# An eight-head graph attention layer as a four-stage pipeline, with its destination scores and edge values computed in another way

## The chip, the cores and the metric

One core of a Trainium2 chip runs the whole program. The metric is device time in microseconds (us) of one execution; the lower, the better. An engine is called by its short name: PE (TensorE) multiplies matrices, with PEld for its weight loads, DVE is VectorE, ACT is ScalarE, POOL is GpSimd and SP is SyncE, which here only starts transfers.

## What is computed

The reference runs seven message-passing layers over one graph of 3125 nodes with 256 features and 53125 edges, sorted by destination. The change is in the first layer, an attention layer with 8 heads of 32 features:

```python
h = (x @ W.T).reshape(n, H, D)                       # H = 8, D = 32
h_src = h[src]; h_dst = h[dst]
alpha = einsum('ehd,hd->eh', h_src, a_src) + einsum('ehd,hd->eh', h_dst, a_dst)
enc = relu(edge_attr @ edge_W.T + edge_b).reshape(-1, H, D)
alpha = alpha + sum(enc * h_dst, axis=-1)
alpha = where(alpha >= 0, alpha, 0.2 * alpha)
ex = exp(alpha - segment_max(alpha, dst)[dst])
out = segment_sum(h_src * ex[..., None], dst) / segment_sum(ex, dst)   # attn written out
```

Four layers that only sum neighbours' rows follow, and then two attention layers with 4 heads, without edge values.

## The kernel before

**Tiles and groups.** The edges are padded to 416 tiles of 128 and worked off in 52 groups of 8 tiles. For each layer a table of node rows lies in DRAM: 272 numbers a node in layer 0 (256 values, 8 source scores, 8 destination scores), 256 in the sum layers, 264 in layers 5 and 6. Before each layer `node_pe`, `node_act` and `node_dve` make the next table from the last result, in 5 chunks, which SP stores (`store_tables`, L369); layer 0's table is made at the start.

**Gathers.** POOL fetches one table row for each edge with indirect DMAs of 128 rows. Every layer has 8 of them a group for the source rows (L1377). Layer 0 has 8 more, for the destination rows (L1367).

**A group of layer 0** (`edge_pe`, `edge_act`, `edge_dve`). SP loads destination numbers, segment marks and edge attributes (L1291 to L1294). PE multiplies the attributes (4 rows, float32) by `w_edge` (L470). DVE takes the relu and multiplies by the gathered destination rows (L919), sums each head's 32 products (L924), adds the scores (L927, L954) and builds the tables of penalties (L940 to L947). The segment maxima go back and forth: PE turns the scores (L482), DVE scans both ways (L964, L965), PE takes the ends (L486, L487), DVE carries them over the tiles (L972 to L980), PE spreads the carries (L492), DVE takes the maxima (L983 to L990), PE turns back (L495), and ACT takes the exponentials (L725, L727). DVE weighs the source rows tile by tile (L905), and PE sums them by a one-hot matrix (L404, L408), whose distances ACT computes (L717, L721). DVE adds the window to `acc` (L842). The source rows have 2 buffers. One engine's step holds the whole of this for one group; only the edge products of half a group are drawn forward.

**A group of layers 5 and 6** (`gat_pe`, `gat_act`, `gat_dve`) has 4 row buffers and another order: while PE sums group g (L577), the chain of maxima for group g + 1 runs between the pieces of the sum, weights are applied in place, half a group at a time (L1057), and one-hot matrices alternate between two places. The penalties were computed once, at the start, into DRAM, and SP loads them with four other transfers a group (L1280 to L1288). The destination scores come from PE, by a product of a transposed one-hot matrix (L1012) with a few node rows (L541).

**Start.** SP starts 25 loads; DVE then computes the penalties and positions (up to L1458), which SP writes to DRAM (L1263 to L1268) and awaits before it stores any table.

Of the kernel before, what the change touches and what calls it, by code (L numbers as in the profile page):

```python
# [33 lines left out]
P = 128  # L34
# [13 lines left out]
T = 8  # L48
# [11 lines left out]
LOADS = 25  # L60
# [4 lines left out]
SEG_LOADS = {0: 48, 5: 80, 6: 80}  # L65
SUM_BUFS = 4
ROW_BUFS = [2 if k[0] == "gat_edge" else SUM_BUFS for k in LAYERS]
# [11 lines left out]
def gnn_program(nc, a, out, stop):  # L79
    last_stage = NL - 1 if stop is None else stop  # L80
    ctx = ExitStack()
    with ctx:
# [20 lines left out]
        w_edge = sb("w_edge", [4, D])  # L103
# [21 lines left out]
        onehot = rows[:, 2 * T * TW:2 * T * TW + T * P].rearrange("p (t n) -> p t n", t=T)  # L125
        prod = rows[:, 2 * T * TW + T * P:2 * T * TW + T * P + 4 * D].rearrange("p (t d) -> p t d", t=4)
        msg = rows[:, 4 * T * TW - T * D:4 * T * TW].rearrange("p (t d) -> p t d", t=T)
        drows_all = sb("drows", [P, 2 * 4 * TW])
        drows = drows_all[:, :].rearrange("p (h t w) -> p h t w", h=2, t=4)
        high_row = drows_all[:, 0:2 * T * P].rearrange("p (h e) -> p h e", h=2)  # L130
# [4 lines left out]
        perm = sb("perm", [32, 2, 4, SLOTS])  # L135
        attr_all = sb("attr", [P, 2 * T * P])
        attr = attr_all[0:4, :].rearrange("p (h e) -> p h e", h=2)
# [8 lines left out]
        al2 = sb("al2", [P, 64])  # L146
        al3 = sb("al3", [P, 64])
        dseg = sb("dseg", [64, 2, P + 2], I32)
        marks = sb("marks", [1, 2, 2 * 8 * SLOTS], I32)
        pens = sb("pens", [64, 2, PENS])  # L150
        pen = pens[:, 0, 0:P + 1]
        pen_first = pens[:, 0, P + 1:2 * P + 1]
        pen_last = pens[:, 0, 2 * P + 1:3 * P + 1]
        pen_row = sb("pen_row", [1, 2 * 8 * SLOTS])
        fwd = sb("fwd", [64, P])
        bwd = sb("bwd", [64, P])
        segmax = sb("segmax", [64, P])
        shifted = sb("shifted", [64, P])
        edge_row = sb("edge_row", [1, 2 * 8 * SLOTS])
        carry_row = sb("carry_row", [1, 2 * 8 * SLOTS])  # L160
        carry_th = sb("carry_th", [1, 2, 64])
        rescale = sb("rescale", [8, 1])
        rescale_e = sb("rescale_e", [8, 1])
        resc_f = [sb(f"resc_f{p}", [P, FC]) for p in range(2)]
        resc_h = [sb(f"resc_h{p}", [8, 1]) for p in range(2)]
        ex8 = sb("ex8", [P, 2, T, 9])
        ex4 = sb("ex4", [P, 2, T, 4])
# [6 lines left out]
        in_tile = rT[0:NG, 0, T * P:2 * T * P]  # L174
        seg_of_tile = rT[0:TQ, 1, 0:4 * (P + 2)].bitcast(I32).rearrange("p (j w) -> p j w", j=4)
# [5 lines left out]
        enc_ps = [ps[:, p, 0:2 * D].rearrange("p (t d) -> p t d", t=2) for p in range(2)]  # L181
        sum_ps = [[ps[:, 2 + 2 * b + f, 0:P] for f in range(FC)] for b in range(2)]
        sums_ps = [ps[:, 2 + 2 * b:4 + 2 * b, 0:P] for b in range(2)]
        den_ps = ps[0:9, 4, 0:P]
        alT_ps = ps[0:64, 5, 0:P]
        carry_ps = ps[0:64, 5, P:P + 2]
        edge_ps = ps[0:1, 5, 192:320]
        back_ps = ps[:, 5, 320:384]
        resc_ps = ps[:, 5, 384:384 + FC]
        resch_ps = ps[0:8, 5, 388:389]  # L190
        ex_ps = [ps[:, 6 + p, 0:64] for p in range(2)]
        er_ps = ps[:, 4, 0:4 * T]
        gat_resc_ps = ps[:, 0, 0:FC]
        gat_resch_ps = ps[0:4, 0, 4:5]
        gat_ps = [ps[:, 2 + b, 0:D] for b in range(2)]
        gat_den_ps = [ps[0:4, 2 + b, D:D + P] for b in range(2)]

        node_ps = [ps[:, 6 + b, 0:D] for b in range(2)]
        gat_node_ps = [ps[:, 6 + b, 0:D + 4] for b in range(2)]

# [4 lines left out]
        scores = {l: nc.dram_tensor(f"scores{l}", (NPAD + P, 4 * PARTS), BF16, kind="Internal").ap() for l in (5, 6)}  # L205
        near_rows = nc.dram_tensor("near_rows", (TILES, P * 4 * PARTS), BF16, kind="Internal").ap()
        in_tiles = nc.dram_tensor("in_tiles", (NG, T * P), F32, kind="Internal").ap()
        pen_ends = nc.dram_tensor("pen_ends", (2, TILES), F32, kind="Internal").ap()
# [7 lines left out]
        dst_landed = [sem("dst_landed0"), sem("dst_landed1")]  # L216
        rows_free = sem("rows_free")
        drows_free = sem("drows_free")
# [12 lines left out]
        enc_free = sem("enc_free")  # L231
# [26 lines left out]
        act_step = sem("act_step")  # L258
# [58 lines left out]
        def group_loop(eng, step, done=lambda: None, per=None, chain=None):  # L317

            step(0, 0, 0, True)
            if chain:  # L320
                chain.flat()
            with eng.Fori(0, NG // 2 - 1) as i:
                if chain:
                    chain.enter(i, 2 * per)
                step(2 * i + 1, i, 1, False)
# [4 lines left out]
            if chain:  # L330
                chain.flat()
# [1215 lines left out]
```

## Time and profile before

| | us |
|---|---|
| median of 3 runs | 5516.0 (5514.89 to 5521.12) |
| the profiled execution, whole | 5509.97 |
| its span, from first to last instruction | 5508.2 |
| layer 0, from its first gather to the last sum added | 91.5 to 1169.8 |
| layers 5 and 6, their edge loops | about 3990 to 4550 and 4750 to 5330 |

Busy time is given for each engine; engines overlap, so that busy times of several can each be near the span. A releaser ("<-") is what ended an engine's idle time; "issue" means that nothing in the profile explains it. PEclk is the clock granted to TensorE, as a share of 2.4 GHz. A float32 product of PE stands in the trace as two records.

### The profile page before, as it was taken

Reading aid. Unit: us, or ns where it says so; the run is one execution under the profiler, and the core shown is the slowest. Engines: PE = TensorE matmul, PEld = TensorE weight load, DVE = VectorE, ACT = ScalarE, POOL = GpSimd, SP = SyncE. Lnnn points to the kernel's source line nnn. Section 1 sums busy time; section 2 is a strip of 40 time slices with the busy share of each in tenths; the row PEclk is TensorE's granted clock in tenths of the full one; section 3 lists DMA queues with packets and bytes.
Section 4 is the critical chain, followed back from the end, with each engine's and each line's share of the span. In section 5 each row is a group of like instructions: output and inputs, shape, how many; then the busy total and the mean of one; then the engine's idle time right before and its main releaser. Section 6 shows DMA issues by size and latency. Waiting matters only on the chain.

```text
span 5508.2 us, 66855 instructions
## 1 busy us (share of the span) xinstructions
PE 3667.2 (67%) x16350; PEld 2688.7 (49%) x16351; DVE 2261.4 (41%) x6651; ACT 1017.7 (18%) x2763; POOL 3377.8 (61%) x3409
## 2 busy tenths in 40 slices
PE   4777787776665656656666555565577776577764
PEld 3666666654444444444444434444355554455543
DVE  2666666643222222222212332222255555555554
ACT  1222222222000110001000110000243332334322
POOL 2777777720777557773777217774277772777740
PEclk8666666666778787778777667777677776778765
DMA  3433333310333233332333113332255551555520
GB/s 124 113 112 112 111 113 112 113 44 30 105 104 105 82 96 104 104 105 75 105 104 104 45 34 105 104 105 68 75 144 139 142 142 53 150 145 146 146 80 19
DMA packets 332933, 553.52 MB, mean 100 GB/s; under 512 B 175666, under 2 KB 211562, under 8 KB 332306
## 3 DMA queue, kind: packets, MB, share of 16 engines
q0 software_dynamic: 160384, 449.20, 28.5%
q1 hardware_dynamic: 172386, 102.66, 6.9%
q14 instruction: 123, 1.01, 0.1%
q8 instruction: 40, 0.66, 0.1%
HBM read 521.42 MB, written 30.20 MB: 100 GB/s over the span
## 4 chain that ended last, share of the span: by engine, by line
POOL 45%; issue 19%; PE 17%; DVE 11%; DMA 5%; ACT 2%; DVEq 2%; SPq 0%; POOLq 0%; ACTq 0%
POOL rows L1377 41%; PE ps L701 3%; POOL drows L1367 3%; PE ps L577 2%; PE ps L688 2%; DMA rows<-table,src_idx 2%; PE ps L470 2%; PE ps L666 2%; PE ps L672 2%; DMA drows<-table,dst_idx 1%; DVE rows L905 1%; PE ps L650 1%; PE ps L678 1%; DVE rows L1057 1%; DVE inv L1158 1%
## 5 line engine op out<-in xcount | busy, mean ns | idle before, releaser
L1377 POOL DMA_INDIRECT rows<-table,src_idx x2912 | 2958.5, 1016 | 1446.6 <-issue 871.3
L414 PE MATMUL ps<-rows,attr 128*128 128x256 f32 x3328 | 1180.9, 532 | 772.5 <-DMA rows<-table,src_idx 493.7
L414 PEld LDWEIGHTS ps<-rows,attr 128*128 128x128 f32 x3328 | 904.0, 278 | 1016.1 <-DVE attr L833 591.7
L842 DVE TENSOR_TENSOR acc<-acc,ps 128x256 f32 x260 | 108.7, 418 | 1520.2 <-PE ps L421 1520.2
L1367 POOL DMA_INDIRECT drows<-table,dst_idx x416 | 394.9, 949 | 210.2 <-issue 117.4
L775 ACT ACTIVATE rows<-ps 128x256 f32<-128x256 f32 x208 | 79.9, 384 | 2061.6 <-PE ps L414 2061.6
L833 DVE TENSOR_SCALAR attr<-iota,local 128x128 f32<-128x128 f32 x1664 | 354.0, 302 | 199.9 <-issue 183.9
L470 PE MATMUL ps<-w_edge,attr 4*128 4x256 f32 x832 | 304.9, 525 | 82.3 <-DVEq L923 74.8
L577 PE MATMUL ps<-rows,attr 128*128 128x260 f32 x832 | 315.9, 531 | 33.3 <-DVE rows L1057 33.3
L577 PE MATMUL ps<-rows,w_roots 128*128 128x260 f32 x832 | 311.6, 525 | 27.6 <-DVE rows L1057 27.4
L404 PE MATMUL ps<-rows 128*128 128x128 f32 x1664 | 309.4, 371 | 0.0
L404 PEld LDWEIGHTS ps<-rows 128*128 128x128 f32 x1664 | 299.5, 283 | 1.3
L470 PEld LDWEIGHTS ps<-w_edge,attr 4*128 4x128 f32 x832 | 204.5, 258 | 142.9 <-DVEq L923 83.8
L1057 DVE TENSOR_TENSOR rows<-rows 128x1024 f32<-128x1024 f32 x208 | 250.3, 1203 | 2.4 <-ACT rows L752 1.3
L577 PEld LDWEIGHTS ps<-rows,attr 128*128 128x128 f32 x832 | 202.5, 261 | 88.6 <-DVE rows L1057 39.2
L577 PEld LDWEIGHTS ps<-rows,w_roots 128*128 128x128 f32 x832 | 200.8, 259 | 84.3 <-DVE rows L1057 37.7
L701 PE MATMUL ps<-w_table,rows 128*128 128x256 f32 (+2 forms) x700 | 193.9, 441 | 60.6 <-DVE rows L1182 36.5
L717 ACT ACTIVATE rows<-iota,local 128x128 f32<-128x128 f32 x416 | 127.1, 388 | 485.5 <-DVEq L879 485.5
L701 PEld LDWEIGHTS ps<-w_table,rows 128*128 128x128 f32 x700 | 152.7, 223 | 93.9 <-DVE rows L1182 37.5
L919 DVE SCALAR_TENSOR_TENSOR rows<-ps,drows 128x512 f32<-128x512 f32 x208 | 133.0, 678 | 70.9 <-DMA drows<-table,dst_idx 70.9
L905 DVE TENSOR_TENSOR rows<-rows,ps 128x256 f32<-128x256 f32 x416 | 142.5, 415 | 46.3 <-ACT ps L727 46.3
L1345 POOL CAST split<-rows 128x20 bf16<-128x20 f32 x10 | 2.0, 201 | 256.3 <-ACT rows L822 256.3
(213 smaller groups left out, 4237.9 us busy)
## 6 DMA issues: line engine op xcount, KB each, us to landing
drows<-in_tiles SPq DMA_DIRECT2D x104, 512.0 KB
rows<-table,src_idx POOLq DMA_INDIRECT x2912
table<-rows SPq DMA_DIRECT2D x20, 640.0 KB, 3.3
drows<-table,dst_idx POOLq DMA_INDIRECT x416, 2.8
table<-rows SPq DMA_DIRECT2D x10, 660.0 KB, 3.4
pens<-pen_rows SPq DMA_DIRECT2D x104, 48.1 KB
table<-rows SPq DMA_DIRECT2D x5, 680.0 KB, 3.4
gat_pen_row<-pen_ends SPq DMA_DIRECT2D x208, 0.1 KB
```

The costliest lines, as they stand in the source:

```text
L404: ins = mm(sum_ps[par % 2 if kind == "sum" else 0][f], lhs[:, f * P:(f + 1) * P], hot, start=k == 0, stop=k == T - 1)
L414: ins = mm(node_ps[par % 2], sum_hot[:, par % 2, k, :], src_rows(l, par)[:, k, 0:D], start=k == 0, stop=k == T - 1)
L470: ins = mm(enc_ps[q][:, j, :], attr[:, par, k * P:(k + 1) * P], w_edge[:, :], start=True, stop=True)
L577: ins = mm(gat_node_ps[par], gat_hot[par][:, k, :], src_rows(l, b)[:, k, 0:D + H], start=k == 0, stop=k == T - 1)
L701: ins = mm(ps[:, b, 0:w], x[:, f, k * P:(k + 1) * P], w_table[s + 1][:, f, 0:w], start=f == 0, stop=f == 1)
L717: ins = nc.scalar.activation(onehot[:, k, :], iota[:, 0:P], ACT.Abs, scale=-1.0, bias=local[:, bass.ds(g * T + k, 1)])
L833: return V.tensor_scalar(hot, iota[:, 0:P] if w is None else iota[:, bass.ds(w * P, P)], local[:, bass.ds(g * T + k, 1)], None, ALU.is_equal)
L905: V.tensor_tensor(msg[:, k, :].rearrange("p (h d) -> p h d", h=H), src_rows(l, par)[:, k, 0:D].rearrange("p (h d) -> p h d", h=H), ex_ps[p ...
L919: products.append(ch.done(V.scalar_tensor_tensor(prod[:, 2 * q:2 * q + 2, :], enc_ps[q], 0.0, drows[:, hf, 2 * q:2 * q + 2, 0:D], ALU.max, ...
L1057: V.tensor_tensor(x[:, :, 0:D].rearrange("p t (h d) -> p t h d", h=H), x[:, :, 0:D].rearrange("p t (h d) -> p t h d", h=H), x[:, :, D:D + ...
L1367: pool.indirect_dma_start(drows[:, k // 4, k % 4, :], None, tables[l][:, :], bass.IndirectOffsetOnAxis(ap=dst_idx[:, g * T + k:g * T + k + ...
L1377: pool.indirect_dma_start(src_rows(l, par)[:, k, :], None, tables[l][:, :], bass.IndirectOffsetOnAxis(ap=src_idx[:, g * T + k:g * T + k + ...
```

## The change

In layer 0 alone, but for two details of layers 5 and 6 (`edges` of `gat_pe` takes two products with one row more instead of four, and the product that only copied `rescale_e` is gone):

- POOL's 8 gathers of destination rows are gone. SP loads for each tile 128 consecutive table rows (`spans`), from the tile's first destination on, at an address that it reads from `tile_base` by a register. DVE makes a transposed one-hot matrix of 128x1024 float32 (`turned_hots`) from numbers that SP loads, and PE multiplies the two (`spread`): 8 products of 272 columns, 2 tiles at a time into one place in PSUM.
- The table's row is laid out anew: 8 source scores, then for each head its destination score and its 32 values. The edge values get a 1 in the score's place, so that one product and one sum over 33 give score and edge part together.
- The edge values come from one bfloat16 product of 36 rows a tile (attributes and weights split in three parts each, at the start; attributes over DRAM) instead of one of 4 rows in float32. ACT takes the relu into SBUF, and DVE multiplies and sums, in four quarters.
- The order is that of layers 5 and 6, one stage longer: in step g, DVE weighs group g, maxima are found for g + 1, edge products are made for g + 2 and one-hots for g + 3. Source rows have 4 buffers. The sums have 8 products of 272 columns a group and three transposes, instead of 16 products of 128 columns and 8 small ones.
- The penalties come from DRAM as in layers 5 and 6; DVE's lines L940 to L947 and two copies (L972, L973) are gone.
- At the start, DVE splits 128x1664 attributes and the weights, SP writes 12 more pieces to DRAM, and awaits them.

```diff
+def encode(m, j, h, q):                       # PE, quarter q of group m
+    if not (q == 0 and isinstance(m, int) and m == 0):
+        pe.wait_ge(enc_copied, 4 * m + q)
+    for i in range(2):
+        ins = mm(enc_ps[:, i, :], attr[:, par, k * P:(k + 1) * P], w_enc[:, :], start=True, stop=True)
+def spread(m, j, h, q):
+    pe.wait_ge(span_landed[q], 32 * (m + 1))
+    if not (q == 0 and isinstance(m, int) and m == 0):
+        pe.wait_ge(prod_ready, 4 * m + q)
+    for i in range(2):
+        ins = mm(ps[:, i, 0:TW], edge_turned[:, par, k, :], spans[:, k, :], start=True, stop=True)
...
+def step(g, h, j):                            # PE; n = g + 1, m = g + 2
+    encode(*of_m, 0)
+    spread(*of_m, 0)
+    encode(*of_m, 1)
+    sums(g, j, 0, range(0, 4))
+    turn_scores(n)
+    spread(*of_m, 1)
+    encode(*of_m, 2)
+    edges(n)
+    spread(*of_m, 2)
+    encode(*of_m, 3)
+    carries(n)
+    sums(g, j, 1, range(4, 6))
+    sum_tiles(j % 2, j, range(6, 8)).then_inc(node_ready, 1)
+    spread(*of_m, 3)
+    turn_back(n)
+    turn_sums(g, j)
+    rescales(n, j + 1)
...
+def step(g, h, j):                            # DVE
+    messages(g, j, 0)
+    turned_hots(m + 1, *of_x)
+    add_group(g - 1, (j - 1) % 2)
+    products(m, 0)
+    edge_scores(n, *of_n)
+    messages(g, j, 1)
+    reductions(m, 0)
+    scans(n, *of_n)
+    products(m, 1)
+    carry(n, of_n[0] % 2)
+    reductions(m, 1)
+    products(m, 2)
+    maxima(n, of_n[0] % 2)
+    reductions(m, 2)
+    rescale_node(g, j % 2)
+    products(m, 3)
+    reductions(m, 3)
...
+def edge_tables(x, h, par):                   # SP
+    sp.dma_start(high_row[:, par, :], in_tiles[bass.ds(x, 1), :].partition_broadcast(P)).then_inc(high_landed[par], 16)
+    sp.wait_ge(enc_ready, 4 * x - 4)
+    sp.dma_start(attr[:, par, :], attr_parts[:, bass.ds(x * T * P, T * P)]).then_inc(attr_landed[par], 16)
+    for q in range(4):
+        sp.wait_ge(h_ready, 4 * x + q - 3)
+        for k in (2 * q, 2 * q + 1):
+            node = sp.value_load(tile_base[0:1, bass.ds(x * T + k, 1)], min_val=0, max_val=NPAD - P)
+            sp.dma_start(spans[:, k, :], tables[0][bass.ds(node, P), :]).then_inc(span_landed[q], 16)
+    sp.wait_ge(seg_free, x + 1)
+    # then the penalties: one transfer to pens, two to edge_pen_row
...
-                if kind == "gat_edge":
-                        for k in range(T):
-                            pool.indirect_dma_start(
-                                drows[:, k // 4, k % 4, :], None, tables[l][:, :],
-                                bass.IndirectOffsetOnAxis(ap=dst_idx[:, g * T + k:g * T + k + 1], axis=0)
-                                ).then_inc(dst_landed[k // 4], 16)
```

## Rows read from the trace of the kernel before

**Rows 1.** The page: the span, the last-ending chain by engine, a group, an issue.
```profile
span 5508.2 us, 66855 instructions
...
POOL 45%; issue 19%; PE 17%; DVE 11%; DMA 5%; ACT 2%; DVEq 2%; SPq 0%; POOLq 0%; ACTq 0%
...
L775 ACT ACTIVATE rows<-ps 128x256 f32<-128x256 f32 x208 | 79.9, 384 | 2061.6 <-PE ps L414 2061.6
...
table<-rows SPq DMA_DIRECT2D x20, 640.0 KB, 3.3
```
**Rows 2.** Busy time by stretch: the middles of layer 0 and of layer 5.
```profile
core 0: us, PE busy (x) PEld busy (x) DVE busy (x) ACT busy (x) POOL busy (x), PEclk, DMA share, GB/s
300.00:1000.00 700.00, 552.60 (x2736) 446.78 (x2737) 478.33 (x1581) 150.55 (x484) 532.34 (x551) 0.67 0.39 112
4050.00:4500.00 450.00, 350.99 (x2349) 241.82 (x2349) 254.70 (x748) 171.04 (x529) 358.54 (x301) 0.76 0.53 141
```
**Rows 3.** Groups by line, 300 to 1000 us: busy, mean ns | idle before, releaser.
```profile
L1377 POOL DMA_INDIRECT rows<-table,src_idx x275 | 271.6, 988 | 83.8 <-issue 83.8
L1367 POOL DMA_INDIRECT drows<-table,dst_idx x276 | 261.7, 948 | 84.1 <-issue 78.3 <-DVEq L929 5.8
...
L470 PE MATMUL ps<-w_edge,attr 4*128 4x256 f32 x552 | 200.6, 522 | 51.7 <-DVEq L923 51.5
...
L919 DVE SCALAR_TENSOR_TENSOR rows<-ps,drows 128x512 f32<-128x512 f32 x138 | 88.2, 678 | 44.8 <-DMA drows<-table,dst_idx 44.8
L924 DVE TENSOR_REDUCE al<-rows 128x16 f32<-128x512 f32 x138 | 87.1, 670 | 0.0
```
**Rows 4.** The timeline of layer 0, from 562 us: PE's edge products, twice.
```profile
562.24 1.99 PE L470 MATMUL ps<-w_edge,attr 4*128 4x256 f32 x8
...
567.05 3.78 PE L470 MATMUL ps<-w_edge,attr 4*128 4x256 f32 x8 [2.03 <-DVEq L923]
```
**Rows 5.** Groups by line, 4050 to 4500 us, in layer 5.
```profile
L1377 POOL DMA_INDIRECT rows<-table,src_idx x301 | 359.1, 1193 | 91.8 <-issue 89.0 <-DVEq L1101 2.7
...
L1057 DVE TENSOR_TENSOR rows<-rows 128x1024 f32<-128x1024 f32 x76 | 91.4, 1203 | 0.0
...
L1012 DVE TENSOR_SCALAR attr<-drows,rank 128x1024 bf16<-128x1024 f32 x37 | 27.2, 734 | 0.0
```
**Rows 6.** The timeline of layer 5, 4226 to 4234 us: PE and one gather.
```profile
4226.91 1.15 PE L577 MATMUL ps<-rows,attr 128*128 128x260 f32 x4
...
4233.12 3.83 PE L577 MATMUL ps<-rows,w_roots 128*128 128x260 f32 x8 [0.67 <-DVE rows L1057]
...
4234.18 2.43 POOL L1377 DMA_INDIRECT rows<-table,src_idx  x1 [0.30 <-issue]
```
**Rows 7.** Instructions of lines 846, 1280, 1284, 1291: ns min/median/max, first and last start.
```profile
L846 DVEq TENSOR_LOAD <-base x52: 300/307/551, 128.7 to 1162.1; - x52
...
L1280 SPq DMA_DIRECT2D pens<-pen_rows x104: 727/739/825, 3973.8 to 5291.3; - x104
...
L1284 SPq DMA_DIRECT2D gat_pen_row<-pen_ends x208: 580/603/633, 3974.7 to 5292.7; - x104
...
L1291 SPq DMA_DIRECT2D dseg<-in_dst_seg x52: 480/486/577, 90.8 to 1111.2; - x52
```
**Rows 8.** The timeline of the start, 0 to 135 us.
```profile
40.43 1.28 ACT L785 ACT_TABLE_LOAD   x1 [40.43 <-DVE w_table L1470]
...
50.41 37.11 SPq L375 DMA_DIRECT2D table<-rows  x5
...
91.47 1.11 POOL L1367 DMA_INDIRECT drows<-table,dst_idx  x1 [83.65 <-DMA table<-rows]
```
**Rows 9.** Line 905, first start; then the timeline of layer 0's end.
```profile
L905 DVE TENSOR_TENSOR rows<-rows,ps x416: 414/415/422, 125.8 to 1161.6; 128x256 f32<-128x256 f32 x139
...
1159.24 2.74 DVE L905 TENSOR_TENSOR rows<-rows,ps 128x256 f32<-128x256 f32 x8 [0.89 <-ACT ps L727]
...
1169.41 0.40 DVE L842 TENSOR_TENSOR acc<-acc,ps 128x256 f32 x1
```

More of the change, by code:

```diff
@@ L631, in gat_pe @@
             spread_scores(1, 1, 0)
-            rescales(0)
+            rescales(0, 0)
             gat_loop(pe, step)
@@ new lines, in step @@
+            def step(g, h, j):
+                n = None if is_last(g) else g + 1
+                m = None if n is None or is_last(n) else n + 1
+                b = (j + 1) % SUM_BUFS
+                if m is not None:
+                    encoded(m, 0)
+                    encoded(m, 1)
+                if n is not None:
+                    hot(n, b % 2, 0)
+                if m is not None:
+                    encoded(m, 2)
+                if n is not None:
+                    hot(n, b % 2, 1)
+                if m is not None:
+                    encoded(m, 3)
+                node_sums_out(g, j)
+                if n is not None:
+                    weights(n, b)
+                    rescales(n, b)
@@ L734, in gat_act @@
+            act.wait_ge(aside, ASIDE)
+            nc.scalar.activation(enc.rearrange("p b t (h d) -> p (b t h) d", h=H)[:, :, 0:1], unit[:, :].unsqueeze(2).broadcast_to([P, 4 * H, 1]), ACT.Copy)
+            for q in range(4):
+                encoded(0, q)
+            hot(0, 0, 0)
+            hot(0, 0, 1)
+            for q in range(4):
+                encoded(1, q)
+            weights(0, 0)
+            rescales(0, 0)
+            gat_loop(act, step)
         def gat_act(act, l):
@@ new lines, in edge_dve @@
+            edge_row = edge_perm[TH:TH + 1, :, :, :]
+            V.memset(fwd[TH:TH + 1, :], 1.0)
+            V.memset(bwd[TH:TH + 1, :], 1.0)
+            ch.then(V.memset(edge_row, 0.0))
+            ch.then(V.memset(edge_row[:, 0, :, 0:1], -BIG))
+            ch.then(V.memset(edge_row[:, 1, :, T:SLOTS], -BIG))
+            turned_hots(0, 0, 0)
+            for q in range(4):
+                products(0, q)
+                reductions(0, q)
+            turned_hots(1, 1, 0)
+            turned_hots(2, 2, 0)
@@ L1503, in lay_out @@
     seg = np.stack([dst_p[t * P:t * P + P + 2] for t in range(TILES)])
-    ends, starts = dst_p[0::P][:TILES + 1], dst_p[1::P][:TILES + 1]
     o["dst_seg"] = seg
-    o["dst_seg8"] = np.repeat(seg, 8, axis=0)
-    o["dst_mark8"] = np.stack([np.concatenate([np.tile(m[g * T:g * T + T + 1], 8) for m in (ends, starts)]) for g in range(NG)])
     attr = np.asarray(edge_attr_3)
```

824 lines of the change are left out of this document (463 added, 361 removed).

## The prediction

> **What bounds the kernel now.** I read the page first, for the chain that ended last: POOL holds 45% of it and "issue" 19% [rows 1]. Then the groups by line, over the middle of layer 0. A gather takes 0.988 us for source rows and 0.948 for destination rows, and some 0.30 us of issue lies ahead of each (83.8 us over 275, 84.1 over 276) [rows 3]. Sixteen make 8 x 1.288 + 8 x 1.253 = 20.3 us a group. Against this stands the period: DVE's weighting of source rows starts at 125.8 us for the first group and at 1159.2 for the last, so (1159.2 - 125.8) / 51 = 20.26 us [rows 9]. POOL alone accounts for layer 0's pace; the reader is to see that nothing is left over. The other engines, by stretch: 276 destination gathers are 34.5 groups in 700 us, so that PE is busy 552.6 / 34.5 = 16.0 us a group, DVE 13.9, ACT 4.4 [rows 2, 3]. That is the floor under any gain from POOL: PE is only 4 us behind.
>
> Layer 5 is POOL's too: 301 gathers are 37.6 groups in 450 us, or 11.96 us a group, and 8 x (1.193 + 0.305) = 11.98 [rows 2, 5]. The change takes nothing from POOL there, so that the shorter `edges` and `rescales` of PE are costed at nothing, covered by the gathers; PE is busy 9.3 us of the 12. Uncovered they might give at most some 0.3 us for each of 104 groups. The sum layers are untouched. So everything is decided in layer 0 and at the start.
>
> **POOL after the change.** Half of the gathers go. The rest take 8 x 1.288 = 10.3 us by layer 0's rows, or 12.0 by layer 5's, where they are longer (1.193 us on average, one of 2.43 while DVE weighs rows in SBUF) [rows 5, 6]. The new order has the same weighting in SBUF, so I take 12.0. POOL is no longer the pace at either end, if the others need more. With 4 row buffers instead of 2 its waits are covered.
>
> **DVE after it.** Its loop is that of layer 5 with edge products. Layer 5 costs 254.7 / 37.6 = 6.8 us a group [rows 2]. Added are four products and four sums of 528 numbers; the rows of 512 took 0.678 and 0.670 us, so 4 x (0.70 + 0.69) = 5.6 [rows 3]. Twice as many (tile, head) rows cost little, since the scans run along the 128 edges; 0.3 us for the carries. That is 12.7. The one-hots are written in float32 instead of bfloat16: 0.73 us if nothing changes, up to 1.20 if they cost what 1024 float32 numbers cost in a product of two tiles [rows 5]; I take the lower, as the same instruction. Two node numbers are read into registers a group, 0.31 us each and their arithmetic [rows 7]; some of that shows as idle. DVE: 13.3 us, up to 13.8.
>
> **PE after it.** Before, a group took 8 x 256 + 16 x 128 + 8 x 128 = 5120 float32 columns. After, it takes 8 x 272 for `spread` and 8 x 272 for the sums, 384 for transposes, and 8 x 256 bfloat16 columns. The trace has no such bfloat16 product; it lies between a quarter of a float32 one and the whole. I take the quarter, one pass for four: 4352 + 384 + 512 = 5248. The same work, then, so 16.4 us at the clock of before, and up to 21 if bfloat16 saved nothing. But what decides is the clock. The same eight records of edge products took 1.99 us once and 3.78 us once, the latter after 2.03 us without work [rows 4]: that is 1.94 and 3.69 ns a column, TensorE at 2.4 and 1.2 GHz. With 16.0 - 5120 x 2.83 ns (200.6 us / 34.5 groups / 2048 columns) = 1.5 us for small products [rows 2, 3], PE needs 5248 x 1.94 ns + 1.5 = 11.7 us a group at the full clock, and 20.9 at the half. Layer 0 ran at a mean granted clock of 0.67, layer 5 at 0.76 [rows 2]. In layer 5 the sum runs fast at 4226.9 us and slow again at 4233.1, with only small products in the 5 us between [rows 6]. In the new order no such stretch is left: edge products and `spread` lie between all steps of the chain, and the longest sparse piece is turning back, exponentials and rescaling, under 2 us. So I expect a clock above layer 5's, three quarters of the work at full rate: 14.0 us a group.
>
> **SP after it.** This is what the change adds that looks free and is not. Each of 8 tiles needs a register read (0.307 us on DVE, with the address arithmetic around it, I estimate, 0.75 from start to end) and a transfer whose issue took 0.486 us for 64 rows with a register address; I take 0.42 + 0.1 of address work [rows 7]. That is 8 x 1.3 = 10.4. The penalties take 0.74 + 2 x 0.60, with their gaps 2.5; the row numbers and attributes 0.9; the waits 0.4. Sum 14.2 us. If a span costs as much to issue as the penalties (0.739 us), one takes 1.7, and SP 17.4. Nothing is queued behind SP but its own next transfers. `spans` has one buffer, so that SP starts a quarter's load when PE has used it, and PE waits for it one group later; that slack of a period hides the latency, not the issue time.
>
> **ACT** has 4 relus of 512 numbers a group more, at most twice the 0.384 us of 256 [rows 1], 3.1 us, to 4.4: hidden.
>
> **The pace.** DVE 13.3, PE 14.0, SP 14.2, POOL 12.0. None is far ahead, and they hand over to each other: `spread` waits for the product of the quarter before, the carries for the sums. I take 14.2 for the longest and 0.8 for handovers: 15.0 us a group. Both ends: 13.3, if only DVE counts, and 17.4, if SP does.
>
> **The start.** DVE's split of the attributes comes ahead of everything: 2 subtractions and 3 copies of 1664 columns. By 1.203 us for 1024 [rows 5] the subtractions are 1.95 each, the copies 1.2 to 1.95. With the weights it makes 9 us. More loads: 5. So ACT starts at 54 instead of 40.4 us, and the first store would be due at 64 instead of 50.4 [rows 8]. SP must by then have written and awaited 12 more pieces, 3.8 MB; at 640 KB in 3.3 us [rows 1] that takes 20 us from about 47, and ends near 70. The first gather moves from 91.5 to 111.5: 20 us, between 10 and 30. Then the fill: SP loads two whole groups (28 us) and PE and DVE work them off, where before the first weighting came at 125.8. I put it 34 us after the first gather, at 145.5, 19.7 us later than before. At the end the last two steps have no edge products: 8 us less after the last weighting than the 10.6 of before [rows 9].
>
> **The sum.** 19.7 - 8 + 51 x (15.0 - 20.26) = -257 us. The span is 5508.2 us [rows 1], in an execution of 5509.97; the median of the runs is 5516.0, 0.1% more. The gain is taken from the median: 5516 - 257 = 5259. A pace of 20.03 would give nothing.
>
> **Rivals.**
> (1) PE keeps the full clock and SP issues faster than I think; then DVE is the bound, 13.3 us a group: 5516 + 11.7 - 355 = 5173. For it: the dense order. Against it: SP's sum. The Trainium skill, "TensorE: Matmul & The Clock Gate", What's actually happening, says that half rate is the default state and sustained activity releases it; by that rule this rival is the likely one, as far as PE goes. The rows agree that a sparse stretch precedes the slow products [rows 4, 6].
> (2) PE runs as in layer 0 before: 16.4 us of work and 0.6 of waiting, 17.0 a group: 5516 + 11.7 - 166 = 5361. For it: PE at 0.67 with 16.0 us of work in a period of 20.3.
> (3) SP's loads set the pace at 17.4: 5516 + 11.7 - 146 = 5382. For it: a register read ahead of each span, and an issue as long as that of the penalties [rows 7].
> (4) Slower: the half clock all through. At 1.2 GHz PE needs 20.9 us, with waits 21.3: 5516 + 11.7 + 53 = 5581. It decides from 20.03 us a group, which is over 90% of the work at half rate. Against it: layer 0 did better than that already, at 16.0 us for the same columns [rows 2].
> (5) The change doesn't speed up what it says, because the spans of SP and the gathers share the 16 DMA engines: they were busy 0.53 in layer 5 at 12 us a group [rows 2]. The spans add what a group's gathers cost. From layer 0, 0.39 of 20.3 us for 16 gathers, 4 us for 8: then 0.53 x 12 + 4 = 10.4 us a group, under 15. If they held each other up to 20 us a group: about 5516.
>
> A word on POOL: its gathers grew from 0.948 to 1.193 us where DVE works on two SBUF operands [rows 3, 5]. The Trainium skill, "SBUF — State Buffer", Who interferes with whom, says that VectorE and GpSimd share a pair of ports and that the second to come is blocked; this case's trace agrees (2.43 us for one gather). By that rule, with the one-hots in float32 too, POOL would need more than 12 us, and the clear gain of rival 1 would be the smaller.
>
> **Chances.** The forecast, 14.2 to 16 us a group (5219 to 5310): 0.46. Rival 1: 0.16. Rival 2: 0.13. Rival 3: 0.16. Rival 4: 0.05. Rival 5: 0.04. The range goes from 5180 to 5415: it leaves out the best part of rival 1, rivals 4 and 5, and the far ends of 2 and 3. About 0.2% (11 us) is what a measurement of this kernel can tell from no change. Faster by more than that: 0.91; within: 0.03; slower: 0.06.
>
> **What would show it.** POOL 8 gathers a group, with gaps ahead of the first that wait for free rows; DVE's weighting every 15 us; PE's granted clock above 0.8 in layer 0; SP's span issues at 1.3 us from start to start, nearly without waits; first gather near 111 us, end of layer 0 near 915 instead of 1170; layers 5 and 6 within 5 us. Wrong it would be by SP's price of a span, by a clock below 0.7, or by a start that costs 40 us.

## The result, and the profile of the changed kernel

The changed kernel takes 5702.5 us (5697.4 to 5707.9), the kernel before, measured beside it, 5515.4: a ratio of 1.034, with an interval of 1.033 to 1.035. It is slower by 3.4%, where 5259 us, 4.7% less, were forecast. The profiled execution has a span of 5685.3 us, 177.1 more than before [rows 1]; it is the quickest of the executions on record, and the medians lie 187 us apart.

The page of the changed kernel, busy times (section 1), the slices with the granted clock (section 2), and the groups of the gathers and of DVE's products (section 5):

```profile
span 5685.3 us, 64448 instructions
...
PE 3671.2 (65%) x14530; PEld 2521.3 (44%) x14531; DVE 2217.5 (39%) x5738; ACT 1148.2 (20%) x2920; POOL 2986.3 (53%) x2993
...
POOL 2233333331177737775677605777077773677740
PEclk8677777776777787778777766777667777777775
...
L1577 POOL DMA_INDIRECT rows<-table,src_idx x2912 | 2962.0, 1017 | 2231.2 <-issue 866.7
...
L977 DVE TENSOR_TENSOR norm<-rT,ps 128x528 f32<-128x528 f32 x208 | 146.4, 704 | 210.7 <-PE ps L446 162.1
```

The first nine slices are layer 0. In them POOL is busy two or three tenths of the time, where it was busy 76% before (532.34 us of 700) [rows 2], and no engine is busy throughout in its place: PE has 70% in the window below. The gathers are gone from the bound. A window over the middle of layer 0 (start:end, then busy time and instructions of PE, PEld, DVE, ACT and POOL, granted clock, DMA share, GB/s) and the waits of the same kernel, from 400 to 1100 us:

```profile
300.00:1100.00 800.00, 563.89 (x1916) 351.98 (x1915) 425.75 (x943) 235.31 (x639) 265.59 (x271) 0.71 0.43 123
```

```profile
POOL rows L1577 <- DVEq L1076: 399.0, 29, 14.3
...
PE ps L453 <- issue: 186.9, 29, 7.8
DVE attr L969 <- DMA high_rows<-in_tiles: 163.1, 29, 6.7
```

```profile
SPq L1475 <- PE ps L446: 296.9, 89, 6.3
```

Twenty-nine groups in 700 us are 24.1 us a group, where 20.26 stood before [rows 9]. POOL waits 14 us a group for free rows. DVE waits 5.6 us in every group at L969, the transposed one-hots, for the row numbers `high_rows` that SP loads; and SP, in its turn, stands 10 us a group at L1475, ahead of a span, for PE's products L446, which need DVE's one-hots. Each waits for the other.

**Where the 177 us are.** DVE's weighting of a group in two halves (L1031: first and last start), its last first half, and the last window added to `acc`:

```profile
L1031 DVE TENSOR_TENSOR rows<-rows x104: 1214/1218/1226, 146.2 to 1342.4; 128x1024 f32<-128x1024 f32 x104
...
1340.39 1.23 DVE L1031 TENSOR_TENSOR rows<-rows 128x1024 f32<-128x1024 f32 x1 [2.68 <-ACT rows L808]
...
1347.32 0.40 DVE L1047 TENSOR_TENSOR acc<-acc,ps 128x256 f32 x1
```

The first weighting comes at 146.2 instead of 125.8: 20.4 us. From there the first halves of the 52 groups run to 1340.4, (1340.4 - 146.2) / 51 = 23.4 us a group on average, with the quicker ones at both ends: 51 x (23.4 - 20.26) = 161. From the last group's weighting to the end of layer 0 (1347.7) it is 7.3 us instead of 10.6, 3.3 less. Sum 178. From there to the end of the span both kernels take 4338 us.

**One turn of the circle**, in the changed kernel's timeline (start, duration, instruction, and in brackets the idle time ahead of it with its releaser):

```profile
613.47 2.18 PE L446 MATMUL ps<-rT,attr 128*128 128x272 f32 x4
...
620.32 1.08 PE L446 MATMUL ps<-rT,attr 128*128 128x272 f32 x4
...
623.97 0.73 SPq L1478 DMA_DIRECT2D pens<-pen_rows  x1
...
624.81 1.50 SPq L1482 DMA_DIRECT2D edge_pen_row<-pen_ends  x2
...
626.51 0.34 SPq L1467 DMA_DIRECT2D high_rows<-in_tiles  x1
...
630.29 0.75 DVE L969 TENSOR_SCALAR attr<-high_rows,rank 128x1024 f32<-128x1024 f32 x1 [2.99 <-DMA high_rows<-in_tiles]
...
634.21 0.39 PE L453 MATMUL ps<-ident,al 128*64 128x128 f32 x1 [3.24 <-issue]
...
634.39 2.12 PE L446 MATMUL ps<-rT,attr 128*128 128x272 f32 x4
...
644.31 1.08 PE L446 MATMUL ps<-rT,attr 128*128 128x272 f32 x4
```

The last spread of a group ends at 621.4. Only then may SP start the last two spans (at L1476, to 623.7), then come three loads of penalties, and only then the row numbers of the next group, at 626.5. They land 3.7 us later, and DVE, at the head of its step, goes on at 630.3, 8.9 us after the spread. From the one-hots to the end of the next last spread (645.4) DVE and PE take 15.1 us. 8.9 + 15.1 = 24.0: the whole period. (DVE's wait at L969 is 3.0 here and not 5.6, since DVE had just stood 3.1 us at a turn of its loop; the circle is as long with it.) And the products of PE that lie behind its gap take 2.12 us instead of 1.08: the half clock, 1.2 GHz.

### The profile page after: what moved, and what is told of

It is laid out like the page before. It is cut to its first block, busy times and chain, and to the rows that moved or that the text cites. A ratio compares the mean times of both kernels' runs of the same rounds, so it can differ in the third digit from the quotient of the medians.

```text
span 5685.3 us, 64448 instructions
## 1 busy us (share of the span) xinstructions
PE 3671.2 (65%) x14530; PEld 2521.3 (44%) x14531; DVE 2217.5 (39%) x5738; ACT 1148.2 (20%) x2920; POOL 2986.3 (53%) x2993
## 4 chain that ended last, share of the span: by engine, by line
POOL 38%; PE 27%; issue 21%; DVE 7%; DMA 3%; ACT 1%; DVEq 1%; SPq 1%; POOLq 0%; ACTq 0%
POOL rows L1577 38%; PE ps L481 6%; PE ps L446 5%; PE ps L771 3%; PE ps L758 2%; DMA rows<-table,src_idx 2%; PE ps L647 2%; PE ps L736 2%; PE ps L742 1%; PE ps L433 1%; PE ps L720 1%; PE ps L748 1%; DVE inv L1341 1%; DVE rows L1392 1%; PE ps L458 1%
## 5 line engine op out<-in xcount | busy, mean ns | idle before, releaser
L1151 DVE TENSOR_TENSOR acc<-acc,ps 128x256 f32 x208 | 87.7, 422 | 1513.7 <-PE ps L576 1513.7
L446 PE MATMUL ps<-rT,attr 128*128 128x272 f32 x832 | 345.7, 555 | 4.5 <-DVE attr L969 1.6
L481 PE MATMUL ps<-rows,rT 128*128 128x272 f32 x832 | 325.8, 557 | 26.6 <-DVE rows L1031 26.6
L481 PEld LDWEIGHTS ps<-rows,rT 128*128 128x128 f32 x832 | 216.0, 273 | 91.8 <-DVE rows L1031 29.6
L446 PEld LDWEIGHTS ps<-rT,attr 128*128 128x128 f32 x832 | 204.8, 267 | 73.4 <-issue 27.0
L453 PE MATMUL ps<-ident,al 128*64 128x128 f32 x52 | 20.2, 389 | 326.9 <-issue 317.6
L977 DVE TENSOR_TENSOR norm<-rT,ps 128x528 f32<-128x528 f32 x208 | 146.4, 704 | 210.7 <-PE ps L446 162.1
L787 ACT ACTIVATE rT<-iota,local 128x128 f32<-128x128 f32 x416 | 131.9, 389 | 357.5 <-DVEq L1075 357.5
L800 ACT ACTIVATE rT<-ps 128x512 f32<-128x512 f32 x208 | 124.2, 597 | 253.1 <-PE ps L433 252.3
L861 ACT ACTIVATE w_roots<-iota,local 128x128 f32<-128x128 f32 x416 | 127.2, 388 | 204.5 <-DVEq L1291 204.5
```

Source lines behind the costliest of these rows:

```text
L446: ins = mm(ps[:, i, 0:TW], edge_turned[:, par, k, :], spans[:, k, :], start=True, stop=True)
L481: ins = mm(edge_node_ps[par], edge_hot[par][:, k, :], src_rows(l, b)[:, k, 0:TW], start=k == 0, stop=k == T - 1)
L787: ins = nc.scalar.activation(edge_hot[par][:, k, :], iota[:, 0:P], ACT.Abs, scale=-1.0, bias=local[:, bass.ds(g * T + k, 1)])
L800: nc.scalar.activation(enc[:, q % 2, :, :].rearrange("p t (h d) -> p t h d", h=H)[:, :, :, 1:HEAD], enc_ps.rearrange("p t (h d) -> p t h d ...
L861: ins = nc.scalar.activation(gat_hot[par][:, k, :], iota[:, 0:P], ACT.Abs, scale=-1.0, bias=local[:, bass.ds(g * T + k, 1)])
L977: V.tensor_tensor(prod[:, q % 2, :, :], enc[:, q % 2, :, :], h_ps[:, :, H:TW], ALU.mult).then_inc(prod_ready, 1)
```

## The experiments

Three readings stood against each other. A: the circle through SP's order sets the period. B: PE at the low clock, with its handovers, fills the period, and the wait at L969 only moves if it is taken away. C: gathers and spans share the DMA engines, and make the row numbers land late. The times of before on the chips used were 5496 to 5500 us, against 5515 for the result above; ratios are against the kernel before on the same chip, and steps between kernels are taken from ratios.

**Row numbers ahead of the spans.** One move in SP's order; the next group's row numbers are sent before the spans of this one.

```diff
 def edge_tables(x, h, par):
-    sp.dma_start(high_row[:, par, :], in_tiles[bass.ds(x, 1), :]...)
     sp.dma_start(attr[:, par, :], ...)
+    next_high()                     # high_row of x + 1
     for q in range(4):
         sp.wait_ge(h_ready, 4 * x + q - 3)
```

> SP loads the row numbers (high_row) of group x + 1 before it starts on the spans of group x, instead of behind the last spans and the penalties; nothing else is changed. Theory A (a circle through SP's order: the last spread of a step frees the last spans, behind them stand the penalties, behind these the row numbers, and DVE waits for these at the head of its next step, and so holds back the next last spread): DVE's wait for the row numbers, 297 us over 51 groups in the changed kernel, falls to under 10 us; the pace goes from 24.0 to 17 to 18 us a group, and the time from 5702 to about 5370 (5330 to 5430). Theory B (PE, mostly at 1.2 GHz, and its handovers to DVE fill the period; the wait for row numbers only uses time in which DVE would wait for PE anyway): the wait moves to PE's products, and the time stays within 1% of 5702. Theory C (the row numbers come late because the spans' transfers share the DMA engines with them): issued earlier they still land within the same crowd; most of the gain comes all the same, so this run doesn't tell C from A.

Measured: 5194.4 us, 0.945 (0.943 to 0.947). The direction is A's; the step from 1.034 is 0.089 x 5497 = 490 us instead of the 332 that A gave. Timeline and window of this kernel:

```profile
300.00:800.00 500.00, 446.73 (x2047) 292.48 (x2047) 431.37 (x1004) 245.22 (x684) 292.89 (x288) 0.94 0.70 211
```

```profile
612.80 0.75 DVE L969 TENSOR_SCALAR attr<-high_rows,rank 128x1024 f32<-128x1024 f32 x1
...
618.19 1.16 PE L446 MATMUL ps<-rT,attr 128*128 128x272 f32 x4 [0.18 <-DVE norm L977]
...
621.85 1.08 PE L446 MATMUL ps<-rT,attr 128*128 128x272 f32 x4
```

The wait at L969 is gone, and from the one-hots to the end of the last spread it takes 10.1 us instead of 15.1, in this group with all products at the full clock; the mean granted clock is 0.94 instead of 0.71. Thirty-six groups in 500 us are 13.9 each; from the first weighting to the last it is 13.8. B is refuted: the wait didn't move to PE's products. C isn't settled by this run. With the DMA engines 70% busy the row numbers land after 4.6 us (median) instead of 3.7, so they are delayed; sent this early, nobody waits for them.

**One-hots at another place.** SP's order stays that of the change; in DVE's step `turned_hots(m + 1)` stands behind `reductions(m, 2)` instead of behind `messages(g, 0)`.

> SP as in the changed kernel; DVE makes the transposed one-hots of group g + 3 late in its step (ahead of rescale_node) instead of right behind its first messages. Theory A: the same circle is cut at its other end; the row numbers have most of a step to land, and the time is 5370, within 40 us of the run with the earlier load. Theory B: within 1% of 5702.

Measured: 5201.5 us, 0.947 (0.945 to 0.948). The same gain by cutting the same circle at its other end. DVE still waits 13.2 us at L969 between 400 and 1100 us, where the changed kernel has 163.1.

**A part of the cure.** `next_high()` behind the spans, but ahead of the penalties.

> A dose: the row numbers of group x + 1 are issued behind the spans of group x as in the changed kernel, but ahead of the penalties of x (three transfers, 2.8 us from start to start of the next). Theory A: the circle is shorter by just these 2.8 us, 24.0 to 21.2 us a group, and the time is 5702 - 51 x 2.8 = 5560 (5540 to 5590). Theory B: unchanged, 5702 within 15 us. Theory C: less than A says, since the landing (3.7 us) is what is long.

Measured: 5577.0 us, 1.014 (1.013 to 1.016). The time is within A's range, near its upper end. SP's order ahead of the row numbers is 2.5 us shorter (623.97 to 626.51 above), and 2.8 were expected; the period falls by 2.1 us, from 23.4 to 21.3. The row numbers now land after 4.3 us (median) instead of 3.7, which is about the rest.

**Thin spans in the changed kernel.**

```diff
-    sp.dma_start(spans[:, k, :], tables[0][bass.ds(node, P), :])
+    sp.dma_start(spans[0:16, k, :], tables[0][bass.ds(node, 16), :])
```

> From group 2 on each span transfer brings 16 rows of the table instead of 128, with the same register reads, waits and number of transfers, so the destination scores and edge parts of most edges are computed from stale rows; the order is that of the changed kernel. It takes away the bytes and leaves SP's order. Theory A: within 40 us of 5702, since the circle is made of waits and issues. Theory C (shared DMA engines): the row numbers land in well under 3.7 us and the gathers and spans too; at 3.3 us less a group, 170 us less, 5530.

Measured: 5693.5 us, 1.036 (1.034 to 1.038), with the DMA engines at 0.28 instead of 0.43. Its window, and the landing of its row numbers:

```profile
300.00:800.00 500.00, 350.89 (x1195) 218.07 (x1193) 264.38 (x585) 146.24 (x397) 163.51 (x167) 0.72 0.28 82
```

```profile
DMA to landing us min/median/max: 3.4/3.7/3.8
```

The landing takes 3.7 us as in the changed kernel, and the time is the same. This is what refutes C.

### Why the gain was larger: the clock

**Six idle products in the gap.**

```diff
 pe.wait_ge(msg_ready, 2 * g + half + 1)
+if ks[0] == 0:
+    for _ in range(6):
+        mm(edge_node_ps[b % 2], edge_hot[b % 2][:, 0, :], src_rows(0, b)[:, 0, 0:TW], start=True, stop=True)
```

> The changed kernel with more work for TensorE and nothing else: the first product of each group's sum is made seven times instead of once (six idle copies of 128x272 float32, the result is the same), right ahead of the 6.4 us of a group in which PE waits for the scores to be turned. Six copies are 6 x 0.53 = 3.2 us at the full clock and 6.4 at the half. Theory A in its plain form (the circle through SP's order sets 24.1 us a group, at whatever clock): the copies fit into the gap and the time stays at the 1.034 of the change, 5688 where the kernel before takes 5500. Theory A with the clock as amplifier (the gap is what lowers the granted clock from 0.92 to 0.71, and slow products lengthen the circle in turn): with the gap filled the granted clock of layer 0 rises above 0.8, the four spreads and the two halves of the sum on the circle get up to 4 us shorter, and the kernel gets FASTER with more work: 20 to 22.5 us a group, 5480 to 5610. Theory B (PE's work fills the period): 3.2 to 6.4 us a group more, 5850 to 6010.

Measured: 1.0355 (1.034 to 1.037), not told apart from the change's 1.034. The clock rose to 0.78 on average, but not where it counts (timeline of PE; L491 is the first product of the sum with its idle copies):

```profile
600.05 3.02 PE L491 MATMUL ps<-rows,rT 128*128 128x272 f32 x12
...
602.90 2.00 PE L481 MATMUL ps<-rows,rT 128*128 128x272 f32 x8
610.03 0.39 PE L453 MATMUL ps<-ident,al 128*64 128x128 f32 x1 [5.13 <-issue]
610.22 2.12 PE L446 MATMUL ps<-rT,attr 128*128 128x272 f32 x4
```

5.1 us of gap were left, and all behind it ran at the half clock as before: from 300 to 800 us the second half of the sum is slow in 19 groups of 19, as in the changed kernel. My expectation failed because a mean clock says nothing of the products on the circle.

**Twelve of them.**

> The changed kernel with twelve idle copies of the first product of the sum instead of six. With six, the mean granted clock rose from 0.71 to 0.79, but PE still idled for 5 us ahead of the turned scores in three groups of four, and everything behind that gap (two spreads, the second half of the sum) still ran at the half clock: 2.12, 2.18 and 3.87 us. So the question stayed open. Twelve copies are 6.3 us at the full clock and leave a gap of 2 us. Theory A with the clock as amplifier: the products behind the gap come at the full rate, 1.16 + 1.16 + 2.1 us instead of 8.2, the circle is up to 3.8 us shorter, against some 3 us lost in every fourth group, which already starts late: 20.5 to 22.5 us a group, 5510 to 5620 where the kernel before takes 5500. If the circle does not feel the clock: 5690 to 5730. If the copies run at the half clock they take 12.6 us and lengthen every group: above 5850.

Measured: 5643.8 us, 1.027 (1.024 to 1.029). PE does about 5.8 us more work a group (at the full clock), is busy 88% of the time, and the kernel is 0.7% faster than the change. It is less than expected, since only part of the groups come out fast: from 200 to 1200 us the second half of the sum runs at the full clock in 20 groups of 44. Its timeline of PE, a slow group and a fast one:

```profile
581.85 0.39 PE L453 MATMUL ps<-ident,al 128*64 128x128 f32 x1 [2.17 <-issue]
582.03 2.12 PE L446 MATMUL ps<-rT,attr 128*128 128x272 f32 x4
...
607.75 0.27 PE L453 MATMUL ps<-ident,al 128*64 128x128 f32 x1
607.86 1.08 PE L446 MATMUL ps<-rT,attr 128*128 128x272 f32 x4
...
627.40 0.27 PE L453 MATMUL ps<-ident,al 128*64 128x128 f32 x1 [2.04 <-issue]
```

From one L453 to the next the slow group takes 25.9 us and the fast one 19.7; of those 6.2 us the clock has about 6.1 (4.4 in the stretch from L453 to the end of the sum's second half, 10.2 us instead of 5.8, and 1.7 in the idle copies, 7.46 instead of 5.77); 2.3 are idle time of PE at a turn of the loop (below), and the fast group has a wait of 2.0 that the slow one lacks. Where part of the idle time is filled, part of the groups run fast and the kernel gains although it does more: the low clock behind the wait lengthens the circle. The Trainium skill, "TensorE: Matmul & The Clock Gate", What's actually happening, says that the half rate is the default, and activity releases it. The trace agrees, at 0.71 granted with 70% of busy PE, and 0.94 with 89%.

### What sets 13.9 us a group once the circle is cut

Each of the next four adds or takes something in the kernel with the row numbers ahead (0.945).

**More for DVE:** a sum of 128x528 whose result goes nowhere, once a group.

> The first experiment's kernel with one more sum of 128x528 numbers a group on DVE (its result goes nowhere), 0.69 us. It asks what bounds that kernel at 13.8 us a group, where DVE is busy 87% and PE 90% of the time by the trace. If DVE's order is the bound (rival 1 of the prediction): 51 x 0.69 = 35 us more, 5232 against 5197. If PE's is, or handovers hide it: 5197 to 5205.

Measured: 5295.7 us, 0.964 (0.962 to 0.966). 0.69 us of work cost 0.019 x 5497 / 51 = 2.0 us a group, three times as much, and outside both expectations. The timeline of PE in it shows why; L459 waits for DVE's scans:

```profile
603.65 0.28 PE L459 MATMUL ps<-edge_perm,fwd 65*1 65x72 f32 x2 [1.14 <-DVE bwd L1003]
...
604.24 1.16 PE L447 MATMUL ps<-rT,attr 128*128 128x272 f32 x4 [0.18 <-DVE norm L978]
...
605.97 2.10 PE L482 MATMUL ps<-rows,rT 128*128 128x272 f32 x8
...
616.99 0.28 PE L459 MATMUL ps<-edge_perm,fwd 65*1 65x72 f32 x2 [1.41 <-DVE bwd L1003]
...
617.59 2.11 PE L447 MATMUL ps<-rT,attr 128*128 128x272 f32 x4 [0.19 <-DVE norm L978]
...
620.67 3.95 PE L482 MATMUL ps<-rows,rT 128*128 128x272 f32 x8
```

Two groups that look alike; in the second the clock is down to the half behind an idle 1.4 us, and the last spread comes 3 us later. From 300 to 800 us the second half of the sum is slow in 24 groups of 30, against 5 of 35 in the kernel with the row numbers ahead, and the mean granted clock is 0.84 instead of 0.94.

**More for PE:** two idle copies a group.

> The first experiment's kernel with two idle copies of the first product of the sum a group on PE, 2 x 0.52 = 1.05 us at the full clock. If PE's order is the bound: 51 x 1.05 = 53 us more, 5250 against 5197. If DVE's is: PE has 1 us and more of idle time a group ahead of the sum's second half, so most of it hides, 5197 to 5215.

Measured: 5192.2 us, 0.945 (0.943 to 0.947). One microsecond of PE's work a group costs nothing: PE isn't the bound.

**More for SP:** two register reads a group.

```diff
+for k in range(2):
+    sp.value_load(tile_base[0:1, bass.ds(x * T + k, 1)], min_val=0, max_val=NPAD - P)
 sp.wait_ge(seg_free, x + 1)
```

> The first experiment's kernel with two more register reads a group on SP, between the spans and the penalties, whose values nobody uses. Between two span transfers the trace shows 1.17 us from start to start, 0.33 of them the transfer, so a read with its arithmetic is some 0.8 us. If SP's own issue rate is the bound at 13.8 us a group (it waits only 5 us in 600): 49 x 1.6 = 78 us more, 5275 against 5197, or 40 if the arithmetic without a transfer is half of that. If DVE is: 5197 to 5205.

Measured: 5242.5 us, 0.954 (0.953 to 0.956): 51 us, 1.0 us a group. SP's timeline shows where: from its last span to the penalties it takes 1.1 us longer. SP is a bound too. In the kernel with the row numbers ahead, SP's timeline has no wait in the stretch below (4.9 us in the 500 from 300 to 800), and repeats every 13.8 us:

```profile
617.41 0.35 SPq L1472 DMA_DIRECT2D high_rows<-in_tiles  x1
...
618.88 8.68 SPq L1486 DMA_DIRECT2D rT<-table  x8
...
627.74 0.71 SPq L1488 DMA_DIRECT2D pens<-pen_rows  x1
...
628.56 1.50 SPq L1492 DMA_DIRECT2D edge_pen_row<-pen_ends  x2
...
630.74 0.33 SPq L1479 DMA_DIRECT2D norm<-attr_parts  x1
...
631.28 0.35 SPq L1472 DMA_DIRECT2D high_rows<-in_tiles  x1
```

**Thin spans there:**

> The first experiment's kernel, with spans of 16 table rows instead of 128 from group 2 on (the other rows stay stale, so that most destination scores and edge parts are wrong; no instruction goes). It asks whether the spans' bytes matter once the circle is cut. Theory A says no: the spans land before PE asks, 5194 within 10, and the wait of POOL's gathers for free rows stays. The rival, that 62% busy DMA engines now hold up the gathers and the spans: 0.5 us a group and more, 5165 or less.

Measured: 5184.9 us, 0.942 (0.941 to 0.944), against 0.945 (0.943 to 0.947): the intervals overlap. By the first and last weighting the period is 13.7 instead of 13.8. With DMA at 0.50 instead of 0.70 next to nothing is won; SP issues a thin span 0.02 us quicker, and that alone is 0.16 us a group.

### Towards a better version

**The last spread ahead of the last two tiles of the sum** (`spread(*of_m, 3)` between `sums(g, j, 1, range(4, 6))` and `sum_tiles(..., range(6, 8))`).

> The first experiment's kernel, with one swap in PE's order: the last quarter of the spread stands ahead of the last two tiles of the sum, instead of behind them. In the trace DVE waits 0.5 to 2.2 us a group at its last product for that spread, 0.76 on average over 43 groups. If DVE's own order is now the bound (13.8 us a group, some 11.3 of it busy): 0.5 to 0.76 us a group less, 5155 to 5170 against 5194. If the half microsecond comes back, because turned sums and rescaling are 1 us later and DVE waits there instead: 5194, within 8.

Measured: 5220.4 us, 0.949 (0.948 to 0.951), slower by 24 us, as neither side said. DVE's wait for the spread shrank only from 29 to 24 us in 500, ACT's wait at the rescaling copies grew from 33 to 52, and PE's granted clock fell to 0.88. Which of these came first the run doesn't tell.

**Fewer turns of the loop:** eight groups in a body instead of four.

> The first experiment's kernel (row numbers sent ahead), with eight groups in the body of the loops instead of four: 5 turns and 8 groups written out behind them, instead of 11 turns and 4 groups, in layers 0, 5 and 6. The trace shows DVE idle for 3 us without a releaser at the branch of each turn. If the stall belongs to the turn: 6 turns fewer in layer 0 are 6 x 3 = 18 us less, nothing in layers 5 and 6 where POOL's gathers cover it: 5176 against 5194. If it comes with so much code whatever its form, or is covered by PE: 5194, within 6.

Measured: 5185.4 us, 0.943 (0.941 to 0.945), some 10 us less than 0.945 would give, half of what was expected, and the intervals overlap: a gain isn't shown. The profiles have 3 us between the two, from the first weighting to the last. The stops themselves halve: DVE waits 28.0 us in 11 stops ahead of its weighting with four groups in the body, and 13.2 us in 5 with eight. So a stop of 2.6 us belongs to each turn. The Trainium skill, "Runtime: NRT & Kernel Launch", Instruction fetch mechanics, says that a taken branch to a target which isn't loaded must fetch it first; the trace agrees in the stop's place and count. That it is the fetch no run here shows.

**One-hots on ACT**, on top of that: |rank - number|, then 1 minus it cut at 0, in two places where ACT waits.

```diff
+nc.scalar.activation(at, high_row[:, par, :], ACT.Abs, scale=-1.0, bias=rank[:, 0:1]).then_inc(turned_step, 1)
...
+nc.scalar.activation(at, at, ACT.Relu, scale=-1.0, bias=unit[:, :]).then_inc(edge_turned_ready, 1)
```

> The kernel with eight groups in a loop's body and the row numbers sent ahead, and one more move: the transposed one-hots of layer 0's loop are made by ACT (distance, then 1 minus it, cut at 0: two operations of 128x1024, some 1.15 us each by the second half of the one-hots) instead of by DVE (0.75 us). They stand where ACT waits in the trace: ahead of the third relu, where it idled 1.9 us, and ahead of the copies of the sums, 1.8 to 3.3 us. If DVE's order is the bound, as one more sum of 0.69 us on DVE (2.0 us a group more) and two more products on PE (nothing) say, this gives 0.75 us a group and, PE's clock being near its ceiling, no multiple of it: 5497 x 0.943 - 38 = 5146, 5130 to 5160. If ACT or PE takes over as the bound: 5180 to 5200. If ACT's work holds up the relus and with them the products, the clock falls as in the run with more work for DVE: above 5230.

Measured: 5178.0 us, 0.941 (0.940 to 0.943), 8 us less instead of 38, within the intervals. DVE is relieved; SP is not, and now PE waits for spans (300 to 800 us; 8.9 without this move):

```profile
PE ps L447 <- DMA rT<-table: 20.0, 18, 2.6
```

**Penalties issued by ACT**, with the one-hots on DVE:

```diff
 weights(n, b)
+pens_of(act, m + 1, (j + 3) % 2)    # the three loads, gone from SP
 rescales(n, b)
```

> The kernel with eight groups in a loop's body and the row numbers sent ahead; now the three loads of penalties a group are issued by ACT (behind its exponentials) instead of by SP. SP's step gets shorter by 0.72 + 2 x 0.65 us and the gaps, 3.2 of 13.8. If SP was the only bound near 13.8: the pace falls to DVE's, 12.7 to 13.3 (175 of 200 us busy, and its waits), 25 to 50 us less: 5135 to 5160 against 5185. If DVE's order binds as well: 5185, within 8. If ACT's issuing delays its copies: above 5200.

Measured: 5187.8 us, 0.944 (0.942 to 0.946): no gain. SP now waits (92.7 us from 300 to 800), but ACT's relus come later, and PE's edge products wait for them (waits from 300 to 800 us):

```profile
ACT resc_f L823 <- issue: 82.8, 36, 2.4
...
PE ps L433 <- ACT rT L810: 41.7, 36, 3.9
```

**Both:**

> The last experiment's kernel (one-hots on ACT as well) with the loads of penalties on ACT too. There DVE was relieved of 0.75 us a group and it brought 8 us in all; the trace shows SP issuing without a wait and PE waiting for spans. If SP was the bound there: with 3.2 us a group off SP, the relief of DVE comes out too: 12.3 to 12.9 us a group, 5100 to 5140 where the kernel before takes 5498. If ACT, at 64% busy and now with three transfers to issue, takes over: 5170 or more.

Measured: 5175.7 us, 0.941 (0.940 to 0.943), as without. PE's waits for spans are gone and the time stays: the three transfers take 2.3 to 2.6 us of ACT's order ahead of its first relu, and PE waits 44.7 us for relus (300 to 800 us), where it waited 4.6 with the one-hots alone on ACT. The runs fit a kernel in which, near 13.7 us a group, SP's own order and the ring of DVE, PE and ACT are about equally long, so that a step off one of them leaves the other. That is argued, not shown: both runs that relieve SP load ACT, and how the ring's time is shared within it stays open. The last three kernels beat the kernel before by 5.6 to 5.9%; the single move in SP's order has 5.5 of it.

## Why the prediction was wrong, point by point

- **What bounds the kernel before:** right. POOL's 16 gathers were the pace, and without 8 of them POOL waits.
- **The step that failed** is in the part on SP: "Nothing is queued behind SP but its own next transfers", and that the slack of a period hides the latency. It followed the spans, whose user is PE a group later, and not the transfer that stands behind them in the same order. The row numbers don't depend on PE at all; in SP's order they came behind the wait for the last spread, and DVE wanted them at once, at the head of the next step. The 8.9 us from the last spread to the one-hots, 5.6 of them DVE's wait, stand nowhere in the sum, whose term for handovers was 0.8. The two experiments that cut it, at either end, turn 1.034 into 0.945 and 0.947.
- **SP's issue time:** 14.2 forecast, 13.8 measured where SP never waits. A span took 1.2 us instead of 1.3, 9.6 for 8 instead of 10.4; the rest took 4.2 instead of 3.8. This was the term that I said looks free and is not. It isn't, as more reads on SP show; but the circle hid it.
- **DVE:** 13.3 forecast, 431.4 / 36 = 12.0 busy. Products 0.70 (forecast 0.70), sums 0.69 (0.69), one-hots 0.75 (0.73). Waits for PE's spreads (29.4 us in the 500) and the loop's turns (24.8) fill most of the rest.
- **PE:** 11.7 forecast at the full clock, 446.7 / 36 = 12.4 at 0.94. The expectation of a clock above layer 5's and 14.0 us a group was wrong in the changed kernel (0.71, and 563.9 / 33.2 = 17.0 us) and right in the kernel with the circle cut. The forecast had argued from the order of the instructions, that no long sparse stretch is left; the sparse stretch was DVE's wait, 6.4 us of gap for PE in each group.
- **POOL:** 12.0 forecast, 8 x (1.02 + 0.30) = 10.5 measured with the circle cut. A gather beside DVE's weighting did take 1.9 us, but only one in a group.
- **ACT:** 597 ns a relu, within the bound. Hidden, until it had transfers to issue.
- **The pace:** 15.0 forecast, 23.4 measured, 13.8 once the circle is cut. Term by term, 51 x (23.4 - 15.0) = 428 us of the 443 between forecast and result. The start has 0.7, the end 4.7, and the rest lies between the profiled execution and the median.
- **The start:** first gather at 104.8, 13.3 us later and not 20. DVE starts 2.7 us later, and all behind its split stands 13 us later (casts of 1.0 us, differences of 1.9); the writes of 12 pieces were done before the first store and never the wait. The first weighting at 146.2 against a forecast of 145.5: there the errors cancelled, 6.7 us too much for the first gather and 7.4 too little for the fill (41.4 us instead of 34). That was luck.
- **The end:** 3.3 us shorter, not 8. **Layers 5 and 6:** costed at nothing, and nothing it was.
- **The rivals:** 1 (DVE the bound, 13.3 us, 5173) comes near the time of the cured kernels, 5176 to 5194 on chips where the kernel before takes 5497, but not by its mechanism alone: more work for SP lengthens them as well as more for DVE, and SP's term is nearly as long as forecast (13.8 against 14.2). The shares of the two could not be parted further. 4, the half clock all through, had the sign right and 5581 us, but not the mechanism: the clock fell because of a wait. 5 (sharing of DMA) doesn't set the pace by either run with thin spans. None of the rivals was a circle through two queues, and the one given for the slower side rested on the clock alone; so 0.06 for slower was too little.

## What to carry to other kernels

When a queue gets a new wait, list all that stands behind it in that queue, with each one's user and the moment at which it is needed, and walk the circle: wait, issue, landing, user, and back to what the wait stands for. If its length is over the period forecast, it is the period. Send what depends on nobody ahead of what waits. And a wait that leaves TensorE idle costs more than itself, since what follows runs at the lower clock: of the 10 us a group that one move brought here, 5.6 were the wait at the one-hots and 5.0 the stretch behind it; 3.4 of these lie between L453 and the end of the last spread, where the products ran at the full clock. Half a microsecond came back in the rest of the group.

## What the hardware showed that was not expected

- More work, less time: 12 idle products a group in a gap of PE made the changed kernel 0.7% faster (1.034 to 1.027).
- 0.69 us more on DVE cost 2.0 us a group, and the second half of the sum ran at 1.2 GHz in 24 groups of 30 instead of 5 of 35, in the group shown behind an idle 1.4 us of PE.
- DVE stops for 2.6 us at each turn of a loop, 11 times in layer 0, without any releaser in the trace; with half the turns, half the stops.
- A register read with its arithmetic and the transfer behind it cost SP 1.2 us; the instruction that starts the transfer took 0.33 of it, and the one for 64 penalty rows 0.72.
